# Attention scores of two heads at a time, in the two halves of the partitions

## The chip, the cores and the metric

The kernel runs on one core of one Trainium2 chip. The metric is the device time of one execution in microseconds; the time before is the median of three runs.

## The reference, cut to what matters

Two blocks act on x of shape (4, 512, 256), both conditioned on a vector per batch entry. The first is a transformer layer with 16 heads of dimension 16; the second is an S5 state space layer with a feed-forward part. The change touches the attention of the first:

```python
q = (xn @ wq + bq).reshape(B, S, H, hd).transpose(0, 2, 1, 3)
k = (xn @ wk + bk).reshape(B, S, H, hd).transpose(0, 2, 1, 3)
v = (xn @ wv + bv).reshape(B, S, H, hd).transpose(0, 2, 1, 3)
scores = jnp.einsum('bhqd,bhkd->bhqk', q, k) / math.sqrt(hd)
attn = jax.nn.softmax(scores, axis=-1)
out = jnp.einsum('bhqk,bhkd->bhqd', attn, v)
x = residual + (out.transpose(0, 2, 1, 3).reshape(B, S, D) @ wo + bo)
```

with B = 4, S = 512, D = 256, H = 16, hd = 16. Then follow a layer norm, a feed-forward part (1024 wide, gelu), and the second block.

## The kernel before, in words

The program has five instruction streams written out by hand (SP for the DMAs, GpSimd, ScalarE, VectorE, TensorE), tied by semaphores. It first runs the attention of the four batch entries, one frame each, then the feed-forward and S5 frames.

**Precision.** Products run in fp32r, so each operand is split into a high part (rounded to fp32r) and a low part (the rest). For the scores the parts are stacked along the contraction: `SRCQ` and `SRCK` hold high and low parts of q and k for 8 heads (128 features) at a time, `SRCK` a third copy of the high part (`dup_turn`, L544, on GpSimd). `stack` (L416) lets SP place for each head two times 32 rows of q and two times 32 rows of k into `QS` and `KS`: rows 0 to 31 hold q high and low, rows 32 to 63 the same again, against k high and low, then k low and high. Row 64 is zero in both, rows 65 and 66 hold ones in `KS` and the negated row maximum (high, low) in `QS`. Each head has 512 columns of its own.

**A frame** has 16 steps s (L1417 on TensorE). In step s run:
- `scores_for_max` (L1362), 4 products of 65 rows and 512 columns for head s, one for each tile of 128 queries, two at a time into banks 0, 1 and banks 2, 3; VectorE's `row_max` (L1065) takes the maximum over each such pair of banks in one reduction.
- `scores_less_max` (L1374), 4 products of 67 rows for the four heads of a quad and one tile of 128 keys, six steps behind (`LAG`), into banks 4 and 5 in turn; `exps` (L879) has ScalarE take the exponential of each bank (512 columns) as it comes, into `PT`. The product for head j waits until the exponential of head j-2 is done.
- `values` (L1386), 4 fp32 products of 128 rows and 32 output columns, side by side in the array, one step behind the exponentials, into bank 6.
- turns (`turns_of`, L59), pieces of other work that share bank 7 one after the other. The first turn of a step stands between its two halves, a second one behind the value products. LT: transposes for the next batch's layer norm; Q, K, V: projections of 128 features or two tiles (6 products of 512 columns, or 12 of 256); MX: transpose of the maxima of one quad, negated by ScalarE and VectorE, placed by `negmax` (L431); OT, OB: transposes of the outputs; WO: output projection. The table is by batch: a middle one has LT in steps 2 and 3, OT in 3, 7, 11, 15, MX in 0, 4, 8, 12, Q in 5 and 13, K in 6 and 14, OB in 8 and 9, V in 9 and 10, WO in 10 and 11. In steps 9 to 11 a V or an OT is the second turn, behind the value products.

The first half of a step is the products of `scores_less_max` for j = 0, 1 around two products of `scores_for_max`, the second half the same for j = 2, 3 and then the values. All products are recorded at the helper's line, L1252. Frames: "first" (batch 0, whose exponentials begin in step 6), "middle" (batches 1 and 2, one loop body), "last" (batch 3), and "tail", which holds the last six steps of exponentials and values. SP places stacks six heads ahead, in order with the maxima.

```python
def scores_less_max(b, s, j):
    ...
    if not (isinstance(g, int) and g == 0 and j < 2):
        pe.wait_ge(exp_done, 4 * g + (j - 1))
    mm(bank[4 + j % 2], KS[0:P2_ROWS, h, kt * P:(kt + 1) * P], QS[0:P2_ROWS, h, :], True, True)\
        .then_inc(s2_full, 1)
```

## Time and profile before

| what | us |
|---|---|
| median of 3 runs | 563.9 |
| the three runs | 563.9, 563.49, 572.67 |
| span of the profiled execution | 563.4 |
| TensorE busy in it | 525.9 |
| VectorE, ScalarE, GpSimd busy | 385.5, 298.6, 161.6 |

The span runs from the first to the last instruction of the profiled execution. Engines in the rows: PE is TensorE's matmul, PEld its weight load, DVE VectorE, ACT ScalarE, POOL GpSimd, SP the engine that issues DMAs. A matmul's row lasts until its modelled end, so products that follow each other overlap in the rows: what one costs in a stream is the distance between starts. In the timeline equal instructions in a row are merged (x2, x8), with the time from the first start to the last end.

### The profile page before, as it was taken

How to read it: one execution, taken by the hardware profiler on the slowest of the kernel's cores; microseconds unless marked ns; L12 is line 12 of the kernel's file. 1: busy time of each engine (PE TensorE's matmuls, PEld its weight loads, DVE VectorE, ACT ScalarE, POOL GpSimd, SP SyncE). 2: the span in 40 equal slices, each digit the busy share in tenths (PEclk: the TensorE clock that was granted, in tenths of full speed). 3: DMA queues.
4: the chain of work that ended last, by engine and by line, in shares of the span. 5: the costliest groups of instructions: out<-in, count | busy, mean ns of one | idle time of the engine just before them, and what ended most of it. 6: DMA issues, size and time to landing. Idle time of an engine off the chain costs nothing.

```text
span 563.4 us, 9232 instructions
## 1 busy us (share of the span) xinstructions
PE 525.9 (93%) x3004; PEld 378.2 (67%) x3004; DVE 385.5 (68%) x614; ACT 298.6 (53%) x508; POOL 161.6 (29%) x348
## 2 busy tenths in 40 slices
PE   3678999999999999999998899899999979999996
PEld 3366555455654566545643588698988968898986
DVE  2367777767779776777776446977778896646443
ACT  1222667657567665677677545345424743354442
POOL 3026573301003000474831045405142163031200
PEclk9989999789999999999999999999999989999999
DMA  8964446523344432444202320000000000101011
GB/s 209 311 100 67 83 69 124 102 40 52 64 76 68 66 50 47 73 77 77 38 2 76 101 106 1 1 2 0 0 0 1 1 0 2 39 0 37 1 37 38
DMA packets 20898, 31.55 MB, mean 56 GB/s; under 512 B 5440, under 2 KB 11328, under 8 KB 20096
## 3 DMA queue, kind: packets, MB, share of 16 engines
q1 hardware_dynamic: 20864, 31.12, 26.5%
q8 instruction: 19, 0.31, 0.2%
q14 instruction: 15, 0.12, 0.1%
HBM read 11.83 MB, written 2.10 MB: 25 GB/s over the span
## 4 chain that ended last, share of the span: by engine, by line
PE 76%; DVE 11%; ACT 4%; issue 3%; DMA 2%; SPq 1%; POOL 1%; DVEq 0%; ACTq 0%; POOLq 0%
PE bank L1252 50%; PE banks L1252 22%; DVE STK L1076 3%; DMA WRAW<-in_wqkv 2%; PE banks L368 2%; PE bank L1325 1%; DVE XH L361 1%; DVE STAT L343 1%; ACT STK L956 1%; DVE MX L1069 1%; DVE XN L376 1%; ACT PT L887 1%; DVE X L1200 1%; ACT PT L949 1%; SPq L452 1%
## 5 line engine op out<-in xcount | busy, mean ns | idle before, releaser
L1252 PE MATMUL bank<-STK 128*128 128x256 f32 (+1 forms) x1024 | 214.4, 325 | 5.1 <-ACT PT L887 2.8
L1252 PEld LDWEIGHTS bank<-STK 128*128 128x128 f32 (+1 forms) x1024 | 146.5, 191 | 71.1 <-ACT PT L887 49.6
L887 ACT ACTIVATE PT<-bank 128x512 f32<-128x512 f32 x256 | 148.1, 596 | 64.8 <-PE bank L1252 55.4
L1069 DVE TENSOR_REDUCE MX<-banks 128x2 f32<-128x1024 f32 x128 | 154.9, 1218 | 32.7 <-PE banks L1252 32.0
L1252 PE MATMUL banks<-XN,STK 128*128 128x512 f32 x384 | 101.6, 403 | 0.7 <-ACT STK L956 0.4
L1076 DVE TENSOR_TENSOR STK<-PT,STK 128x512 fp32r<-128x512 f32 (+1 forms) x68 | 57.1, 843 | 63.3 <-ACT STK L956 63.2
L949 ACT ACTIVATE PT<-banks,VEC_SB 128x512 f32<-128x512 f32 x64 | 44.1, 689 | 98.7 <-PE banks L1252 96.6
L1252 PE MATMUL banks<-STK 65*128 65x512 f32 x256 | 83.1, 407 | 2.6 <-DMA STK<-SRCK 2.0
L1252 PEld LDWEIGHTS banks<-XN,STK 128*128 128x128 f32 x384 | 69.2, 191 | 16.9 <-ACT STK L956 3.9
L1252 PE MATMUL bank<-PT,AO 128*32 128x512 f32 x512 | 69.9, 619 | 0.0
L1252 PEld LDWEIGHTS banks<-STK 65*128 65x128 f32 x256 | 49.1, 195 | 9.8 <-issue 2.3
L353 POOL TENSOR_SCALAR VE<-MV 128x4 f32<-128x4 f32 x16 | 7.5, 467 | 159.5 <-DVE MV L347 159.5
L956 ACT ACTIVATE STK<-banks,VEC_SB 128x512 fp32r<-128x512 f32 x64 | 43.6, 682 | 0.0
L547 POOL CAST SRCK<-SRCK 128x512 fp32r<-128x512 f32 x7 | 4.3, 611 | 120.8 <-DVE SRCK L1033 120.8
L1252 PE MATMUL bank<-XN,WQ 128*128 128x512 f32 x96 | 27.4, 427 | 7.1 <-DVE XN L376 5.7
L361 DVE TENSOR_SCALAR XH<-X,MV,RSTD 128x256 f32<-128x256 f32 (+1 forms) x64 | 25.6, 462 | 3.6 <-POOL RSTD L355 3.6
L1252 PEld LDWEIGHTS bank<-XN,WQ 128*128 128x128 f32 x96 | 19.5, 206 | 12.7 <-issue 6.1
L806 POOL TENSOR_TENSOR X<-X,AO 128x1024 f32<-128x1024 f32 (+1 forms) x8 | 19.9, 2482 | 23.7 <-DMA AO<-in_c_sw 23.1
L343 DVE BATCH_NORM_STATS2 STAT<-X 128x6 f32<-128x256 f32 (+1 forms) x64 | 22.3, 409 | 4.7 <-DMA X<-in_x 4.3
L1252 PEld LDWEIGHTS bank<-PT,AO 128*32 128x32 f32 x512 | 10.2, 109 | 21.7 <-issue 14.5
L355 POOL TENSOR_TENSOR RSTD<-VE,MINUS_HALF 128x4 f32<-128x4 f32 x16 | 19.6, 1228 | 1.3
L376 DVE TENSOR_TENSOR XN<-XNF,XN 128x512 fp32r<-128x512 f32 x24 | 16.6, 692 | 0.8
(128 smaller groups left out, 538.5 us busy)
## 6 DMA issues: line engine op xcount, KB each, us to landing
STK<-SRCQ SPq DMA_DIRECT2D x128, 64.0 KB, 2.3
STK<-SRCK SPq DMA_DIRECT2D x128, 64.0 KB, 2.3
PT<-in_wmod SPq DMA_DIRECT2D x1, 2560.0 KB, 13.9
X<-in_x SPq DMA_DIRECT2D x4, 512.0 KB, 13.8
WRAW<-in_w SPq DMA_DIRECT2D x2, 1024.0 KB, 4.9
PT<-in_w SPq DMA_DIRECT2D x2, 1024.0 KB, 7.7
out_y<-X SPq DMA_DIRECT2D x8, 256.0 KB, 2.1
WRAW<-in_wqkv SPq DMA_DIRECT2D x1, 768.0 KB, 10.2
```

The source lines that it names most:

```text
L343: op = nc.vector.bn_stats(STAT[:, tt, :], x_tile(b, tt))
L355: nc.gpsimd.tensor_tensor(RSTD[:, :], VE[:, :], MINUS_HALF[:, :], ALU.pow).then_inc(ln_rstd, 1)
L361: op = nc.vector.tensor_scalar(XH[:, tt, :], x_tile(b, tt), MV[:, tt, 0:1], RSTD[:, tt:tt + 1], ALU.subtract, ALU.mult)
L368: op = nc.tensor.transpose(into[:, tt * P:(tt + 1) * P], XH[:, tt, k * P:(k + 1) * P], IDENT[:, :])
L376: nc.vector.tensor_tensor(parts_(1, k), full[:, k, :], parts_(0, k).bitcast(F32), ALU.subtract).then_inc(ready, 1)
L806: g.tensor_tensor(x_batch(b), x_batch(b), bias.unsqueeze(1).to_broadcast([P, TT, D]), ALU.add).then_inc(x_bias, 1)
L887: a.activation(PTV[:, kt, j, :], bank[4 + j % 2], ACT.Exp, scale=SCALE).then_inc(exp_done, 1)
L949: a.activation(HF[:, ft % 2, :], bank[UP_BANK + ft % 2], func, bias=vec(b1, ft))
L956: a.activation(HH[:, ft, :], bank[UP_BANK + ft % 2], func, bias=vec(b1, ft)).then_inc(n["h_hi"], 1)
L1069: v.reduce_max(MX[:, (s // 4) % 2, s % 4, 2 * half:2 * half + 2], PS1[:, 2 * half:2 * half + 2, :], AX_X).then_inc(s1_free, 1)
L1076: return v.tensor_tensor(to, raw, hi.bitcast(F32), ALU.subtract)
L1252: return nc.tensor.matmul(out_, lhsT, rhs, start=start, stop=stop, skip_group_check=True)
```

## The change

Two heads now share their columns: the even head of a pair lies in partitions 0 to 63, the odd one in 64 to 127. A stack has 48 rows, three times 16 (q high, low, high against k high, high, low), without the product of the two low parts and without the zero row; the exponentials' product adds 2 rows for the maximum, so 50. The products of a pair follow each other, each in 64 rows of the array, one in each half, into two different banks. `scores_for_max` now does one tile of 128 queries for both heads of a pair in a turn, over two steps; `scores_less_max` does two heads (banks 4 and 5, now one tensor), and ScalarE takes one exponential over both banks, 1024 columns. The next pair waits until that exponential is done. `SRCQ` gets a third part as `SRCK` has (one more copy on GpSimd, at the start on ScalarE). SP places a head's stack with 2 DMAs of 48 rows instead of 4 of 32, and a quad's negated maxima with 4 DMAs instead of 2. The scores take half of `STK`'s columns, so the feed-forward weights lie behind them.

```diff
-ZERO_ROW, MAX_HI, MAX_LO = 64, 65, 66
-P1_ROWS, P2_ROWS = 65, 67
+PAIRS = H // 2
+HALF = P // 2
+P1_ROWS = 3 * HD
+P2_ROWS = P1_ROWS + 2
...
-        SRCQ = sb("SRCQ", [P, 2, 2, S], F32R)
+        SRCQ = sb("SRCQ", [P, 2, 3, S], F32R)
...
-        MX = sb("MX", [P, 2, 4, TT])
+        MX = sb("MX", [P, 2, 2, 2, TT])
...
-        QS = STK[0:P2_ROWS, 0:H * S].rearrange("p (h t) -> p h t", h=H)
-        KS = STK[0:P2_ROWS, H * S:2 * H * S].rearrange("p (h t) -> p h t", h=H)
+        QS = STK[:, 0:PAIRS * S].rearrange("p (h t) -> p h t", h=PAIRS)
+        KS = STK[:, PAIRS * S:2 * PAIRS * S].rearrange("p (h t) -> p h t", h=PAIRS)
...
-        W1P = STK[:, 0:4096].rearrange("p (s k n) -> p s k n", s=2, k=KT)
-        HH = STK[:, 4096:8192].rearrange("p (f t) -> p f t", f=FT)
-        W2P = STK[:, 8192:12288].rearrange("p (s f n) -> p s f n", s=2, f=FT)
-        HL = STK[:, 12288:16384].rearrange("p (f t) -> p f t", f=FT)
+        HH = STK[:, 0:4096].rearrange("p (f t) -> p f t", f=FT)
+        HL = STK[:, 4096:8192].rearrange("p (f t) -> p f t", f=FT)
+        W1P = STK[:, 8192:12288].rearrange("p (s k n) -> p s k n", s=2, k=KT)
+        W2P = STK[:, 12288:16384].rearrange("p (s f n) -> p s f n", s=2, f=FT)
...
+        PS2 = ctx.enter_context(nc.psum_tensor("banks4_5", [P, 2, 512], F32))
+        PS = [ctx.enter_context(nc.psum_tensor(f"bank{i}", [P, 512], F32)) for i in range(6, 8)]
+        bank = [PS1[:, i, :] for i in range(4)] + [PS2[:, i, :] for i in range(2)] + [p[:, :] for p in PS]
...
+        def rows_of(h, first, last):
+
+            return slice(HALF * (h % 2) + first, HALF * (h % 2) + last)
+
+        def q_stack_of(h, last):
+            return QS[rows_of(h, 0, last), h // 2, :]
+
+        def k_stack_of(h, last):
+            return KS[rows_of(h, 0, last), h // 2, :]
...
-            sp.wait_ge(const_ready, 2)
-            for stacks, row, constant in ((QS, ZERO_ROW, 0), (KS, ZERO_ROW, 0), (KS, MAX_HI, 32), (KS, MAX_LO, 32)):
-                sp.dma_start(stacks[row:row + 1, :, :].bitcast(F32),
-                             ROWS[constant:constant + 1, :].unsqueeze(1).to_broadcast([1, H, S]))\
-                    .then_inc(s_const_rows, 16)
+            sp.wait_ge(const_ready, 1)
+            for half in range(2):
+                sp.dma_start(KS[rows_of(half, P1_ROWS, P2_ROWS), :, :].bitcast(F32),
+                             ROWS[0:2, :].unsqueeze(1).to_broadcast([2, PAIRS, S])).then_inc(s_const_rows, 16)
...
-                alone(sp, src_dup, b * 2 + (o + 1))
+                alone(sp, src_dup, b * 4 + 2 * (o + 1))
                 if positive(b):
-                    alone(sp, exp_done, b * 64 + (16 * (h // 4 + 1) - 64))
-                nc.sync.dma_start(QS[0:32, h, :].bitcast(F32), SRCQ[r:r + HD, o, :, :].bitcast(F32))\
+                    alone(sp, exp_done, b * 32 + (8 * (h // 4 + 1) - 32))
+                nc.sync.dma_start(q_stack_of(h, P1_ROWS).bitcast(F32), SRCQ[r:r + HD, o, :, :].bitcast(F32))\
                     .then_inc(stack_ready[h], 16)
-                nc.sync.dma_start(QS[32:64, h, :].bitcast(F32), SRCQ[r:r + HD, o, :, :].bitcast(F32))\
+                nc.sync.dma_start(k_stack_of(h, P1_ROWS).bitcast(F32), SRCK[r:r + HD, o, :, :].bitcast(F32))\
                     .then_inc(stack_ready[h], 16)
-                nc.sync.dma_start(KS[0:32, h, :].bitcast(F32), SRCK[r:r + HD, o, 0:2, :].bitcast(F32))\
-                    .then_inc(stack_ready[h], 16)
-                nc.sync.dma_start(KS[32:64, h, :].bitcast(F32), SRCK[r:r + HD, o, 1:3, :].bitcast(F32))\
-                    .then_inc(stack_ready[h], 16)
 
             def negmax(q, turn):
 
                 alone(sp, misc_free, turn + 1)
-                for part, row in ((0, MAX_HI), (1, MAX_LO)):
-                    nc.sync.dma_start(QS[row:row + 1, 4 * q:4 * q + 4, :].bitcast(F32),
-                                      NEGMX[:, q, part, :].bitcast(F32)).then_inc(negmax_ready[q], 16)
+                for half in range(2):
+                    for part in range(2):
+                        row = rows_of(half, P1_ROWS + part, P1_ROWS + part + 1)
+                        nc.sync.dma_start(QS[row, 2 * q:2 * q + 2, :].bitcast(F32),
+                                          NEGMX[8 * half:8 * half + 8, q, part, :].bitcast(F32))\
...
             sp.wait_ge(misc_free, 3)
-            for h in range(3):
+            sp.wait_ge(src_dup, 1)
+            for h in range(4):
                 q_stack(h)
             sp.wait_ge(misc_free, 4)
-            sp.wait_ge(src_dup, 1)
-            for h in range(3):
+            sp.wait_ge(src_dup, 2)
+            for h in range(4):
                 k_stack(h)
-            for h in range(3, 6):
+            for h in range(4, 6):
                 q_stack(h)
                 k_stack(h)
             frame(0, "first")
...
-                g.tensor_copy(SRCK[:, o, 2, :], SRCK[:, o, 0, :].bitcast(F32)).then_inc(src_dup, 1)
+                g.tensor_copy(SRCQ[:, o, 2, :], SRCQ[:, o, 0, :].bitcast(F32)).then_inc(src_dup, 1)
+                g.tensor_copy(SRCK[:, o, 1, :], SRCK[:, o, 0, :].bitcast(F32)).then_inc(src_dup, 1)
...
+            act.wait_ge(src_hi, 1)
+            a.activation(SRCQ[:, 0, 2, :], SRCQ[:, 0, 0, :].bitcast(F32), ACT.Copy).then_inc(src_dup, 1)
             turn(3, "K", 0, 0)
             act.wait_ge(src_hi, 2)
-            a.activation(SRCK[:, 0, 2, :], SRCK[:, 0, 0, :].bitcast(F32), ACT.Copy).then_inc(src_dup, 1)
+            a.activation(SRCK[:, 0, 1, :], SRCK[:, 0, 0, :].bitcast(F32), ACT.Copy).then_inc(src_dup, 1)
...
-            def exps(b, s, js):
+            def exps(b, s, two):
 
                 g = 16 * b + (s - LAG)
                 kt = (s - LAG) % 4
-                for j in js:
-                    act.wait_ge(s2_full, 4 * g + (j + 1))
-                    if j == 0 and not (isinstance(g, int) and g < 4):
-                        act.wait_ge(pv_done, g - 3)
-                    a.activation(PTV[:, kt, j, :], bank[4 + j % 2], ACT.Exp, scale=SCALE).then_inc(exp_done, 1)
+                act.wait_ge(s2_full, 2 * g + (two + 1))
+                if two == 0 and not (isinstance(g, int) and g < 4):
+                    act.wait_ge(pv_done, g - 3)
+                a.activation(PTV[:, kt, 2 * two:2 * two + 2, :], PS2[:, :, :], ACT.Exp, scale=SCALE)\
+                    .then_inc(exp_done, 1)
...
+                        exps(b, s, 0)
                     for one in turns[s][0:1]:
                         turn(*one)
                     if has_p2:
-                        exps(b, s, (2, 3))
+                        exps(b, s, 1)
...
-            def row_max(b, s, half):
-
-                n = 32 * b + (2 * s + half)
+            def row_max(b, s, turn_):
+
+                n = 32 * b + (2 * s + turn_)
                 dve.wait_ge(s1_full, n + 1)
-                v.reduce_max(MX[:, (s // 4) % 2, s % 4, 2 * half:2 * half + 2], PS1[:, 2 * half:2 * half + 2, :],
-                             AX_X).then_inc(s1_free, 1)
+                v.reduce_max(MX[:, (s // 4) % 2, :, (s // 2) % 2, 2 * (s % 2) + turn_],
+                             PS1[:, 2 * turn_:2 * turn_ + 2, :], AX_X).then_inc(s1_free, 1)
...
-            def scores_for_max(b, s, half):
-
-                n = 32 * b + (2 * s + half)
-                if half == 0:
-                    pe.wait_ge(stack_ready[s], 64 * b + 64)
-                if positive(b) or 2 * s + half >= 2:
+            def scores_for_max(b, s, turn_):
+
+                n = 32 * b + (2 * s + turn_)
+                pair, qt = s // 2, 2 * (s % 2) + turn_
+                if s % 2 == 0 and turn_ == 0:
+                    for h in (2 * pair, 2 * pair + 1):
+                        pe.wait_ge(stack_ready[h], 32 * b + 32)
+                if positive(b) or 2 * s + turn_ >= 2:
                     pe.wait_ge(s1_free, n - 1)
-                for one in range(2):
-                    qt = 2 * half + one
-                    op = mm(bank[qt], QS[0:P1_ROWS, s, qt * P:(qt + 1) * P], KS[0:P1_ROWS, s, :], True, True)
+                for h in (2 * pair, 2 * pair + 1):
+                    op = mm(bank[2 * turn_ + h % 2], q_stack_of(h, P1_ROWS)[:, qt * P:(qt + 1) * P],
+                            k_stack_of(h, P1_ROWS), True, True)
                 op.then_inc(s1_full, 1)
 
-            def scores_less_max(b, s, j):
+            def scores_less_max(b, s, two):
 
                 g = 16 * b + (s - LAG)
                 q, kt = ((s - LAG) // 4) % 4, (s - LAG) % 4
-                h = 4 * q + j
-                if kt == 0 and j == 0:
-                    pe.wait_ge(negmax_ready[q], 32 * b + (32 if s >= LAG else 0))
-                if not (isinstance(g, int) and g == 0 and j < 2):
-                    pe.wait_ge(exp_done, 4 * g + (j - 1))
-                mm(bank[4 + j % 2], KS[0:P2_ROWS, h, kt * P:(kt + 1) * P], QS[0:P2_ROWS, h, :], True, True)\
-                    .then_inc(s2_full, 1)
+                pair = 2 * q + two
+                if kt == 0 and two == 0:
+                    pe.wait_ge(negmax_ready[q], 64 * b + (64 if s >= LAG else 0))
+                if not (isinstance(g, int) and g == 0 and two == 0):
+                    pe.wait_ge(exp_done, 2 * g + two)
+                for h in (2 * pair, 2 * pair + 1):
+                    op = mm(bank[4 + h % 2], k_stack_of(h, P2_ROWS)[:, kt * P:(kt + 1) * P], q_stack_of(h, P2_ROWS),
+                            True, True)
+                op.then_inc(s2_full, 1)
...
-                        pe.wait_ge(s_const_rows, 64)
+                        pe.wait_ge(s_const_rows, 32)
                     if has_p2:
                         scores_less_max(b, s, 0)
                     if has_p1:
                         scores_for_max(b, s, 0)
-                    if has_p2:
-                        scores_less_max(b, s, 1)
                     for one in turns[s][0:1] if not turn_first else []:
                         turn(*one)
                     if has_p2:
-                        scores_less_max(b, s, 2)
+                        scores_less_max(b, s, 1)
                     if has_p1:
                         scores_for_max(b, s, 1)
-                    if has_p2:
-                        scores_less_max(b, s, 3)
```

TensorE, first batch, two steps of which the first has K's products as its turn: before, as the program has them (banks 0 to 3 are the maxima's, 4 and 5 the exponentials', 6 the values', 7 the turns').

```order
L1252 MATMUL bank4<-STK 128x512
L1252 MATMUL banks0_3<-STK 128x512 x2
L1252 MATMUL bank5<-STK 128x512
L1252 MATMUL bank7<-XN,WQ 128x512 x6
L1252 MATMUL bank4<-STK 128x512
L1252 MATMUL banks0_3<-STK 128x512 x2
L1252 MATMUL bank5<-STK 128x512
L1252 MATMUL bank6<-PT,AO 32x512 x4
```

The same place after the change:

```order
L1262 MATMUL banks4_5<-STK 128x512 x2
L1262 MATMUL banks0_3<-STK 128x512 x2
L1262 MATMUL bank7<-XN,WQ 128x512 x6
L1262 MATMUL banks4_5<-STK 128x512 x2
L1262 MATMUL banks0_3<-STK 128x512 x2
L1262 MATMUL bank6<-PT,AO 32x512 x4
```

The two products for the exponentials of a half, which stood on both sides of the maxima's, now stand together ahead of them; the number of products is the same.

ScalarE, first batch, the steps with Q's and K's copies, before (PT holds the exponentials):

```order
L887 ACTIVATE PT<-bank5 128x512 [waits s2_full]
L856 ACTIVATE SRCQ<-bank7,VEC_SB 128x512 [waits stack_ready14,stack_ready13,stack_ready15,s1_full,misc_full]
L887 ACTIVATE PT<-bank4 128x512 [waits s2_full]
L887 ACTIVATE PT<-bank5 128x512 [waits s2_full]
L887 ACTIVATE PT<-bank4 128x512 [waits pv_done,s2_full]
L887 ACTIVATE PT<-bank5 128x512 [waits s2_full]
L856 ACTIVATE SRCK<-bank7,VEC_SB 128x512 [waits misc_full]
```

And after:

```order
L897 ACTIVATE PT<-banks4_5 128x1024 [waits pv_done,s2_full]
L865 ACTIVATE SRCQ<-bank7,VEC_SB 128x512 [waits stack_ready14,stack_ready13,stack_ready15,s1_full,misc_full]
L897 ACTIVATE PT<-banks4_5 128x1024 [waits s2_full]
L897 ACTIVATE PT<-banks4_5 128x1024 [waits pv_done,s2_full]
L865 ACTIVATE SRCK<-bank7,VEC_SB 128x512 [waits misc_full]
```

Each two exponentials have become one; Q's copy stands ahead of the exponential of the second half, as before.

## Rows read from the trace of the kernel before

**Rows 1.** the page, part 1: busy us (share of the span) and instructions

```profile
PE 525.9 (93%) x3004; PEld 378.2 (67%) x3004; DVE 385.5 (68%) x614; ACT 298.6 (53%) x508; POOL 161.6 (29%) x348
```

**Rows 2.** busy time by stretch: stretch, length, busy us (count) per engine, PEclk, DMA, GB/s

```profile
57.03:96.25 39.22, 38.66 (x205) 22.55 (x204) 30.15 (x33) 26.55 (x48) 21.66 (x86) 1.00 0.49 80
96.25:168.14 71.89, 71.16 (x360) 40.77 (x357) 51.93 (x69) 44.53 (x80) 7.09 (x13) 0.93 0.41 75
168.14:235.80 67.66, 66.33 (x360) 38.69 (x357) 51.61 (x69) 44.36 (x80) 10.18 (x18) 1.00 0.39 63
168.14:187.50 19.36, 18.03 (x99) 8.98 (x95) 17.95 (x31) 13.85 (x25) 4.92 (x7) 1.00 0.34 55
235.80:293.34 57.54, 57.54 (x304) 30.34 (x300) 43.02 (x47) 40.27 (x74) 35.07 (x126) 1.00 0.29 48
293.34:299.54 6.20, 5.46 (x29) 1.74 (x25) 4.75 (x13) 4.45 (x9) 2.16 (x2) 1.00 0.02 4
```

**Rows 3.** timeline of PE, a plain step: start us, us, engine line op, form, count

```profile
242.46 0.50 PE L1252 MATMUL bank<-STK 67*128 67x512 f32 x1
242.79 0.63 PE L1252 MATMUL banks<-STK 65*128 65x512 f32 x2
...
244.44 0.41 PE L1252 MATMUL bank<-STK 67*128 67x512 f32 x1
244.78 1.07 PE L1252 MATMUL bank<-PT,AO 128*32 128x512 f32 x8
245.77 0.50 PE L1252 MATMUL bank<-STK 67*128 67x512 f32 x1
```

**Rows 4.** timeline, a score product that waits for an exponential

```profile
280.39 1.31 ACT L887 ACTIVATE PT<-bank 128x512 f32<-128x512 f32 x2 [1.22 <-PE bank L1252]
...
281.76 0.19 PEld L1252 LDWEIGHTS bank<-STK 67*128 67x128 f32 x1 [0.18 <-ACT PT L887]
```

**Rows 5.** groups by form: line engine op, count | busy us, mean ns | idle before

```profile
L887 ACT ACTIVATE PT<-bank 128x512 f32<-128x512 f32 x256 | 148.1, 596 | 64.8 <-PE bank L1252 55.4
...
L973 ACT ACTIVATE SRCK<-PT 128x512 fp32r<-128x512 f32 x8 | 4.9, 632 | 12.1 <-DVE PT L1181 12.1
...
L982 ACT ACTIVATE STK<-PT 128x1024 fp32r<-128x1024 f32 x2 | 2.0, 1070 | 0.0
...
L1252 PEld LDWEIGHTS bank<-PT,AO 128*32 128x32 f32 x512 | 10.2, 109 | 21.7 <-issue 14.5 <-ACT PT L887 7.2
```

**Rows 6.** timeline, a step with Q's products in its first half

```profile
188.54 1.54 PE L1252 MATMUL bank<-XN,WQ 128*128 128x512 f32 x6
...
189.92 0.40 PE L1252 MATMUL bank<-STK 67*128 67x512 f32 x1
...
190.36 0.69 ACT L856 ACTIVATE SRCQ<-bank,VEC_SB 128x512 fp32r<-128x512 f32 x1 [1.02 <-PE bank L1252]
...
190.95 1.07 ACT L887 ACTIVATE PT<-bank 128x512 f32<-128x512 f32 x2
```

**Rows 7.** timeline of PE, steps with V, WO and OT

```profile
206.92 1.69 PE L1252 MATMUL bank<-WQ,XN 128*128 128x256 f32 x12
208.45 0.40 PE L1252 MATMUL bank<-STK 67*128 67x512 f32 x1
...
209.39 1.99 PE L1252 MATMUL bank<-WO,AO 128*128 128x256 f32 x8
211.04 0.59 PE L1252 MATMUL bank<-STK 67*128 67x512 f32 x1
...
219.61 0.66 PE L1325 MATMUL bank<-IDENT,AO 128*128 128x128 f32 x4
220.02 0.48 PE L1252 MATMUL bank<-STK 67*128 67x512 f32 x1
```

**Rows 8.** busy time by stretch, around the fall of the clock in the second batch

```profile
102.00:106.40 4.40, 3.73 (x21) 1.90 (x20) 3.90 (x7) 2.64 (x6) 4.32 (x7) 1.00 0.60 99
106.40:116.70 10.30, 10.30 (x36) 5.04 (x35) 6.45 (x10) 4.73 (x8) 0.45 (x1) 0.50 0.35 56
```

38 lines of the change are left out of this document (15 added, 23 removed).

## The prediction

> **What bounds the kernel now.** The page comes first: TensorE is busy for 525.9 of 563.4 us [rows 1]. A share over the whole span says little about the attention part, so the next view is the busy time by stretch [rows 2]: from 57 to 293 us TensorE is busy practically throughout (66.33 of 67.66 us in the middle batch that starts at 168.14), ScalarE 44.36, VectorE 51.61. One stretch differs: in steps 0 to 4 of a middle batch (168.14 to 187.50) VectorE is busy 17.95 of 19.36 us, with layer norm and splits beside the row maxima. There VectorE sets the pace, elsewhere TensorE's instruction stream does.
>
> The timeline of TensorE then shows a plain step (two score products of each kind in either half, then the value products) [rows 3]: 3.31 us. A product of 512 columns starts 0.23 us after the one ahead; the first behind a wait or behind the value products takes 0.34 (242.46 to 242.79), since its weights are not in yet; the last waits 0.10 more for the change to 32-column tiles (0.34 from 244.44 to 244.78); the value products take 1.00. So a second half is 0.34 + 0.47 + 0.33 + 1.00 = 2.14 us of TensorE work. The value products also show what tiles do: 8 fp32 products of 512 columns in 1.00 us, less than the 8 x 0.23 that even one pass each would take in a row, so four tiles side by side do run together.
>
> **The exponential's loop.** Before, banks 4 and 5 take turns: ScalarE reads one while TensorE fills the other. After, both are filled, read by one exponential, and filled again: nothing overlaps. The handoff is read where a product waited for ScalarE [rows 4]: two exponentials end at 281.70 (280.39 + 1.31), the weight load starts at 281.76 (0.06), the product ends 0.50 after such a load (the 0.50 of rows 3), and the next exponential starts 0.03 later. The one of 1024 columns is not in the trace. Two copies of ScalarE from SBUF are: 1070 ns for 1024 columns, 632 for 512 [rows 5]; the difference, 0.44, on top of 0.60 for the exponential gives 1.03 us (bounds: 0.94, two starts 0.47 apart, as the 1.07 for two of them leaves [rows 6], and 1.20, two whole ones).
>
> The pair's second product ends later than the first by an unknown offset. Lower bound 0.02: the 512 weight loads of the value products last 109 ns each but cover only 10.2 us together, 0.02 each [rows 5], so loads of different tiles overlap too. Upper bound 0.23: the tiles don't overlap. I take 0.05, near the row of the tiles, with some more for loads of 128 columns instead of 32. The loop is 0.06 + 0.50 + 0.05 + 0.03 + 1.03 = **1.67 us**, twice a step.
>
> The Trainium skill ("TensorE: Matmul & The Clock Gate", Part 3: Packing small matmuls) has products in different row groups start about 4 ns apart, and the same with one increment on the last. By it the loop would be 1.62 us; the trace of before has column tiles only, which agree in kind.
>
> **The change part by part.** TensorE's part of a half becomes: pair for exponential 0.34, pair for maximum 0.23 (0.33 where the array's tiling changes behind it), then the value products 1.00: second half 0.34 + 0.33 + 1.00 = 1.67, which happens to equal the loop. A turn (an inserted piece of other work) with full rows in the first half costs 0.34 + 0.33 + turn + 0.10 for the change back. This 0.10 twice is what the pairs add: the padding row that made the old stacks 65 rows is gone, and with it full-row mode throughout. The Trainium skill ("TensorEngine Tiling (Array Packing)", Key Properties) says that a change of tiling mode drains the array; the 0.10 ahead of the value products agrees.
>
> By kind of step:
> - Plain, or with a short turn (MX, OT, OB) hidden in the first half: 2 x 1.67 = 3.34 against 3.31 before. Nothing is gained; what TensorE saves turns into waiting for ScalarE. Queued behind the second pair's new wait stand the pair for the maximum, the value products and the turns; VectorE's row maximum comes by as much later in the step, and has the time.
> - Q in the first half: Q's products take 1.38 (188.54 to 189.92) [rows 6]. First half 0.34 + 0.33 + 1.38 + 0.10 = 2.15. Then ScalarE must first do Q's copy: it started 0.44 after the next score product (190.36 against 189.92), so about 0.34 after it now, and the exponential follows 0.59 behind (190.95), ends at 0.34 + 0.59 + 1.03 = 1.96, handoff 0.06: 2.02. Step 4.17. K's copy has no such waits: the last of six products ends 0.16 after the next product's start (188.54 + 1.54 against 189.92), 0.06 with the 0.10 between, so the copy starts at 0.09: the exponential ends at 1.71, handoff 0.06, 1.77; step 3.92. The pair 8.09.
> - V (1.53, 206.92 to 208.45), WO (1.65, 209.39 to 211.04), OT behind the value products (0.41, 219.61 to 220.02) [rows 7]. V behind the value products: second half 1.67 + 1.53 = 3.20. WO: first half 0.67 + 1.65 + 0.10 = 2.42. V in the first half (first batch): 0.67 + 1.43 (by the 1.53 less its 0.10 change) + 0.10 = 2.20.
>
> Middle batch, 67.66 before: steps 0 to 4 VectorE-bound, between 17.95 and 19.36; I take 18.9, near what they take now, as the row maxima stay as many and of the same form. Steps 5, 6: 8.09. Steps 7 to 9: 3.34 + 3.37 (an MX behind the values, 0.03 assumed) + 1.67 + 3.20 = 11.58. Steps 10, 11: 2.42 + 3.20 + 2.42 + 2.08 (1.67 + 0.41) = 10.12. Steps 12 to 15: 3.34 + 8.09 + 3.34 = 14.77. Sum 63.46: **4.2 us less, twice**.
> First batch from its step 6 (39.22): 3.9 (K) + 5 x 3.34 + 2 x 3.87 + 8.09 = 36.4: **2.8 less**. Last batch (57.54): 14 x 3.34 + (2.42 + 1.67) + (2.42 + 2.08) = 55.35: **2.2 less**. Tail, exponentials and values only, 3.10 a step now (6.20 for two): 3.34, four such steps: **1.0 more**; the other two hold more work.
>
> Costs put at nothing, with their cover. The second copy of a source on POOL delays a stack DMA by one copy, against more than a step of slack. SP's queue: 2 stack DMAs a head instead of 4, 4 for the negated maxima instead of 2: per quad 8 + 4 against 16 + 2, so SP gets shorter, and nothing on TensorE's path waited for it but once at the start. Without that cover a late maximum would stall the first product of a quad. The start (SP places the first two heads' stacks with 6 DMAs, in place of 8 for the first head alone) gains between 0 and 1.5; what follows also waits for ScalarE's other copies there, so 0.5. The feed-forward part, past 313 us, keeps its instructions; W1P moves off the scores' columns, for which nobody waited.
>
> Sum: 0.5 + 2.8 + 8.4 + 2.2 - 1.0 = 12.9. Span 563.4 - 12.9 = 550.5; the median of the runs is 0.5 above the span, so **551.0 us**, 2.3% faster. About 67 halves hang on the loop (12 in the first batch, 9 in each middle one, 29 in the last, 8 in the tail), so 0.1 us in it is 6.7 us in the time: exponential 0.94 gives 545, 1.20 gives 562.
>
> **Rivals.**
> *The loop is dear, the tiles still overlap* (offset near 0.23 from serial weight loads, or a slow 1024-column exponential): 67 x 0.18 = 12 us back, some 563, no change. For it: no row shows weight loads of 128 columns overlapping. Against: the value products' loads do.
> *Slower: the row tiles run one after the other.* Then TensorE's second half is 0.57 + 0.57 + 1.00 = 2.14 again and the first waits for a loop of 1.85, so a plain step takes 3.99 against 3.31. First batch +4.5, middle +4.8 each, last +8.7, tail +3: 26 more, some 589. The gain is gone once a half costs 0.19 more (12.9 / 67), and here both halves do (1.85 and 2.14 against 1.67). Against it: the column tiles in rows 3.
> *The clock.* Just before 106.4 us TensorE was busy 3.73 of 4.40 us, with two short gaps; then the granted clock was 0.50 (1.2 of the two levels 1.2 and 2.4 GHz) for 10.3 us [rows 8]. That batch took 71.89 against 67.66: 4.2 us for one such stretch. After the change each plain step has gaps like these. Five or six more stretches cost 21 to 25: 572 to 576. Against it: the tail, 5.46 busy of 6.20, stays at 1.00 [rows 2].
> *VectorE bounds more than steps 0 to 4*: at 51.61 a batch it lies 12 under 63.5, so its in-order waits would have to cost more than now: 556 or so.
>
> **How the numbers follow.** Forecast (540 to 560) 0.5; dear loop or VectorE 0.15; clock 0.2; serial 0.15. The measurement tells about 2% from no change, and that is 552.6 here, within the forecast's own range: 0.36 of its 0.5 lie below, and some 0.05 of the second lie there too. Faster 0.41, no change 0.35 (0.14 + 0.09 + 0.12), slower 0.24 (0.15 + 0.09). The range runs from 539 (cheap loop and exponential) to 580, which leaves out the serial case.
>
> **What would show it.** Right: 128 exponentials of 128x1024 at about 1.03 us; two products of a pair starting within 0.05; TensorE waiting for ScalarE ahead of most second pairs; plain steps 3.3 to 3.4 us, steps 10 and 11 down from 11.6 to about 10.1. Wrong: pair starts 0.2 apart; plain steps near 4; several stretches at clock 0.50; stretches in which TensorE waits for stack or maximum DMAs.

## The result, and the profile after

The changed kernel takes 558.4 us (median of 20 runs, 555.8 to 562.5) against 565.2 of the kernel before beside it. Runs of one kernel differ by their granted clock, and where the slow ones are left out, as in every ratio here, the time is 0.992 of that before (95% interval 0.990 to 0.994): 0.8% faster. The forecast was 551.0 us and 2.3% faster.

The busy time by stretch of the kernel after, cut at the places of [rows 2] (columns as there: stretch, length, busy time and count of each engine, TensorE's granted clock, DMA share, GB/s):

```profile
54.16:92.63 38.47, 34.26 (x206) 14.88 (x204) 30.06 (x33) 23.86 (x28) 22.77 (x88) 0.96 0.46 82
92.63:157.37 64.74, 57.87 (x360) 26.35 (x356) 51.44 (x69) 40.35 (x48) 8.21 (x15) 1.00 0.35 56
157.37:222.13 64.76, 57.85 (x360) 26.27 (x356) 51.41 (x69) 40.26 (x48) 10.35 (x20) 1.00 0.33 50
222.13:279.17 57.04, 46.93 (x305) 17.92 (x302) 43.73 (x47) 36.43 (x42) 36.06 (x126) 1.00 0.24 36
279.17:299.25 20.08, 14.33 (x79) 5.21 (x75) 11.08 (x26) 12.21 (x14) 2.57 (x2) 0.83 0.16 54
299.25:315.00 15.75, 12.62 (x56) 7.02 (x57) 5.50 (x10) 7.72 (x11) 0.00 (x0) 0.78 0.24 73
```

Beside the forecast's terms, all in us of the profiled executions:

| stretch | before | forecast | after |
|---|---|---|---|
| start, to the exponentials of step 6 | 57.03 | 56.5 | 54.16 |
| first batch from there | 39.22 | 36.4 | 38.47 |
| middle batch 1 | 71.89 | 67.7 | 64.74 |
| middle batch 2 | 67.66 | 63.46 | 64.76 |
| last batch | 57.54 | 55.35 | 57.04 |
| tail | 16.74 | 17.7 | 20.08 |
| feed-forward and S5 | 253.32 | 253.3 | 256.45 |
| span | 563.4 | 550.5 | 555.7 |

The table already tells where to look: the second middle batch is off by 1.3 at an undisturbed clock, the last by 1.7, and the tail with what follows by 5.5, at clocks of 0.83 and 0.78 where the kernel before had 1.00 in its tail and in the 20 us behind it. The start and the first middle batch made up 5.3 of it; the latter since the half-clock stretch of [rows 8] did not come back, which the sum had kept. That the time still lies within the forecast's 540 to 560 is in part the luck of these two.

A plain step of the kernel after on TensorE's timeline (start, time, engine, line, operation, what ended the idle time ahead of it), against [rows 3]; the transpose for MX fits into the first half's wait:

```profile
222.13 0.74 PE L1262 MATMUL banks<-STK 50*128 50x512 f32 x4
222.83 0.27 PE L1330 MATMUL bank<-IDENT,MX 128*16 128x128 f32 x1
223.75 0.73 PE L1262 MATMUL banks<-STK 50*128 50x512 f32 x4 [0.65 <-ACT PT L897]
224.42 1.06 PE L1262 MATMUL bank<-PT,AO 128*32 128x512 f32 x8
225.41 0.74 PE L1262 MATMUL banks<-STK 50*128 50x512 f32 x4
```

Four products that took 0.23 apart now take 0.66 to 0.67 in all with the change to the value products: the row tiles run side by side. The loop is 223.75 - 222.13 = 1.62 (forecast 1.67), the second half 1.66 (forecast 1.67), the step 3.28 (forecast 3.34, before 3.31). And ScalarE, by timeline, then TensorE at Q, at the WO turn and at step 10 of the last batch:

```profile
222.68 1.02 ACT L897 ACTIVATE PT<-banks 128x1024 f32<-128x1024 f32 x1 [0.64 <-PE banks L1262]
```

```profile
176.99 1.65 PE L1262 MATMUL bank<-XN,WQ 128*128 128x512 f32 x6
178.57 0.74 PE L1262 MATMUL banks<-STK 50*128 50x512 f32 x4
...
197.07 1.99 PE L1262 MATMUL bank<-WO,AO 128*128 128x256 f32 x8
198.99 0.73 PE L1262 MATMUL banks<-STK 50*128 50x512 f32 x4
...
256.81 0.73 PE L1262 MATMUL banks<-STK 50*128 50x512 f32 x4 [1.34 <-DMA STK<-NEGMX]
```

Q now costs 1.58 to the next score product (178.57 - 176.99), against 1.38 [rows 6]; WO 1.92 against 1.65 [rows 7]; and once TensorE waits 1.34 us for the DMAs of the negated maxima.

### The profile page after: what moved, and what is told of

It reads as the page before. It is cut to its first block, busy times and chain, and to the rows that moved or that the text cites. A ratio compares the mean times of both kernels' runs of the same rounds, so it can differ in the third digit from the quotient of the medians.

```text
span 555.7 us, 8919 instructions
## 1 busy us (share of the span) xinstructions
PE 489.9 (88%) x3004; PEld 328.8 (59%) x3004; DVE 384.1 (69%) x614; ACT 283.9 (51%) x381; POOL 166.4 (30%) x354
## 4 chain that ended last, share of the span: by engine, by line
PE 65%; DVE 13%; ACT 12%; issue 5%; DMA 2%; POOL 1%; SPq 1%; DVEq 0%; ACTq 0%; POOLq 0%
PE banks L1262 39%; PE bank L1262 24%; ACT PT L897 8%; DVE STK L1087 3%; PE banks L382 2%; DVE MX L1080 2%; DVE STAT L357 1%; DVE XH L375 1%; ACT STK L967 1%; DVE XN L390 1%; DMA PT<-in_wmod 1%; DVE XN L388 1%; DVE X L1210 1%; ACT PT L960 1%; DMA STK<-SRCK 1%
## 5 line engine op out<-in xcount | busy, mean ns | idle before, releaser
L1262 PE MATMUL banks<-STK 128*128 128x256 f32 (+2 forms) x1280 | 200.0, 353 | 31.9 <-ACT PT L897 25.5
L1262 PEld LDWEIGHTS banks<-STK 128*128 128x128 f32 (+2 forms) x1280 | 139.1, 189 | 105.3 <-ACT PT L897 73.4
L897 ACT ACTIVATE PT<-banks 128x1024 f32<-128x1024 f32 x128 | 130.9, 1022 | 75.1 <-PE banks L1262 74.5
L1262 PE MATMUL banks<-XN,STK 128*128 128x512 f32 x384 | 102.9, 407 | 0.7 <-ACT STK L967 0.4
L1087 DVE TENSOR_TENSOR STK<-PT,STK 128x512 fp32r<-128x512 f32 (+1 forms) x68 | 55.8, 824 | 64.6 <-ACT STK L967 64.5
L555 POOL CAST SRCQ<-SRCQ 128x512 fp32r<-128x512 f32 x7 | 4.3, 612 | 109.6 <-DVE SRCK L1044 109.6
L1262 PE MATMUL bank<-XN,WQ 128*128 128x512 f32 x90 | 24.9, 412 | 1.6 <-DVE SRCQ L1044 1.6
L1262 PEld LDWEIGHTS bank<-XN,WQ 128*128 128x128 f32 x90 | 16.2, 191 | 8.9 <-issue 3.6
L382 PE MATMUL banks<-IDENT,XH 128*128 128x128 f32 x96 | 14.4, 299 | 3.7 <-DVE XH L375 3.7
L1262 PEld LDWEIGHTS bank<-WQ,XN 128*128 128x128 f32 x96 | 13.1, 207 | 5.4 <-issue 3.3
```

What stands on the lines that cost most here:

```text
L382: op = nc.tensor.transpose(into[:, tt * P:(tt + 1) * P], XH[:, tt, k * P:(k + 1) * P], IDENT[:, :])
L897: a.activation(PTV[:, kt, 2 * two:2 * two + 2, :], PS2[:, :, :], ACT.Exp, scale=SCALE)\
L1087: return v.tensor_tensor(to, raw, hi.bitcast(F32), ALU.subtract)
L1262: return nc.tensor.matmul(out_, lhsT, rhs, start=start, stop=stop, skip_group_check=True)
```

## The experiments

Theories: **A**, the single exponential's loop ate what the row tiles saved; **B**, changes of the array's tiling around the turns; **C**, the granted clock; **D**, the late maxima. A number behind the letter (A2, A3) is a later form of the same theory. Line numbers are those of each kernel; a line of dots in a diff stands for lines left out.

**One half of the change at a time.** e1 gives each bank its own exponential again:

```diff
-                a.activation(PTV[:, kt, 2 * two:2 * two + 2, :], PS2[:, :, :], ACT.Exp, scale=SCALE)
...
+                for j in (2 * two, 2 * two + 1):
+                    act.wait_ge(s2_full, 4 * g + (j + 1))
...
+                    a.activation(PTV[:, kt, j, :], bank[4 + j % 2], ACT.Exp, scale=SCALE).then_inc(exp_done, 1)
...
```

and each product of a pair waits for the exponential of its own bank only.

> The changed kernel with one exponential of 512 columns for each of the two banks again; each product of a pair waits for the exponential of its own bank only. Stacks, row tiles and the order of the products stay. Theory A (the single exponential over both banks ate the gain: two products, one exponential, nothing overlapped, 1.62 us in a first half that holds 0.74 us of products): a first half without a turn falls from 1.62 to 1.2 to 1.3 us (two exponentials of 0.60), the second half stays at 1.66 (products), a plain step falls from 3.28 to 2.85 to 2.95. About 33 such first halves outside the stretches that VectorE bounds (9 in the first batch, 5 in each middle one, 10 in the last, 4 in the tail): 0.37 x 33 = 12 us, some 546 us, against 558.4 of the changed kernel. Theory B (the gain was eaten by the array's change between 64-row tiles and full rows around the turns): the time stays within 2 us of 558, and since the second product of a pair now starts up to 0.6 us behind the first it may be slower.

Measured: 558.3 us (ratio 0.990, 0.986 to 0.994), as much as the changed kernel. Theory A in this form fell, and the timeline of e1 says why:

```profile
226.24 0.73 PE L1262 MATMUL banks<-STK 50*128 50x512 f32 x4
227.43 1.21 PE L1262 MATMUL banks<-STK 50*128 50x512 f32 x4 [0.46 <-ACT PT L898]
228.57 1.07 PE L1262 MATMUL bank<-PT,AO 128*32 128x512 f32 x8
229.56 0.73 PE L1262 MATMUL banks<-STK 50*128 50x512 f32 x4
```

The first half did fall to 1.19 (226.24 to 227.43), as expected. But the second half's four products now take 1.14 instead of 0.67, since the pair's second product waits for bank 5 and the pair for the maxima stands behind it in order: 1.14 + 0.99 = 2.13, 3.32 in all. The wait moved from one half into the other.

e2 is the other half alone, on the full-row stacks of before:

```diff
                     if has_p2:
                         scores_less_max(b, s, 2)
+                        scores_less_max(b, s, 3)
                     if has_p1:
                         scores_for_max(b, s, 1)
-                    if has_p2:
-                        scores_less_max(b, s, 3)
...
```

with the same in the first half (products 0 and 1), and with `exps` as in the changed kernel.

> The kernel before with the other half of the change alone: full-row stacks of 65 and 67 rows, but the two products for banks 4 and 5 stand together and one exponential of 1024 columns reads both. Theory A: the loop is 0.06 handoff + 0.50 product + 0.23 second product + 0.03 + 1.02 exponential = 1.84 us in a first half, and the second half needs 0.34 + 0.23 + 0.23 + 0.23 + 0.10 + 1.00 = 2.1 us of TensorE: a plain step of 3.95 to 4.0 against 3.31, and 585 to 590 us in all, 25 more than before; so the row tiles by themselves are worth about 30 us and the single exponential costs most of that. Rival (the loop has slack, since the turns and the row maxima fill it): plain steps below 3.6, 575 us or less.

Measured: 630.3 us in one run, at a mean clock of 0.89. Where the clock was full the step is what was expected:

```profile
267.61 1.18 PE L1254 MATMUL banks<-STK 67*128 67x512 f32 x4
269.45 1.20 PE L1254 MATMUL banks<-STK 67*128 67x512 f32 x4 [0.66 <-ACT PT L888]
270.58 1.06 PE L1254 MATMUL bank<-PT,AO 128*32 128x512 f32 x8
271.58 0.72 PE L1254 MATMUL banks<-STK 67*128 67x512 f32 x2
```

1.84 and 2.13, 3.97 in all (the prediction's serial rival: 3.99). The 40 us beyond the expected 585 to 590 go with a low clock, here between 100 and 300 us of its span; no run tells how much of them it explains:

```profile
100.00:200.00 100.00, 95.90 (x425) 53.43 (x429) 66.93 (x94) 50.31 (x59) 12.31 (x21) 0.83 0.37 66
200.00:300.00 100.00, 96.04 (x425) 51.88 (x421) 59.97 (x66) 48.90 (x57) 18.20 (x76) 0.82 0.34 56
```

**The array's tiling, measured by itself.** e3 adds to the end of TensorE's program (8 times each) `whole(4); tiled(2)` and `short(4); tiled(2)`: full-row products in turn with two pairs of 48 rows, whose operands nobody changes any more.

> The changed kernel with a sequence of products for TensorE alone behind its last frame, no waits in it: 24 full-row fp32r products of 512 columns; 12 pairs of 48-row products; 8 times 4 full-row products and 2 pairs; 8 times 4 fp32 products of 256 columns and 2 pairs; value-like products in four column tiles alone, and with 2 pairs between them; full-row products and column tiles in turn. If a change of the array's tiling costs only the 0.10 us of my sum, a group of 4 full-row products (0.92) and 2 pairs (0.46) takes about 1.58 (1.38 and two changes of 0.10). Theory B wants 0.15 to 0.2 at each change: 1.7 to 1.8 us, and as much more around the fp32 products. A pair alone should take 0.23 if the two halves run side by side, 0.46 if they don't. About 40 us more in all.

Its timeline with fp32 products, and its weight loads with fp32r ones:

```profile
576.60 1.99 PE L1262 MATMUL bank<-X 128*128 128x256 f32 x8
578.52 0.73 PE L1262 MATMUL banks<-STK 48*128 48x512 f32 x4
579.18 1.99 PE L1262 MATMUL bank<-X 128*128 128x256 f32 x8
...
624.30 7.17 PE L1262 MATMUL bank<-X 128*128 128x256 f32 x32
631.13 1.28 PE L1262 MATMUL banks<-STK 128*128 128x512 f32 x4
```

```profile
553.65 5.09 PEld L1262 LDWEIGHTS banks<-STK 128*128 128x128 f32 x23 [2.40 <-DVE X L1210]
...
559.32 2.61 PEld L1262 LDWEIGHTS banks<-STK 48*128 48x128 f32 x24 [0.35 <-issue]
562.28 0.77 PEld L1262 LDWEIGHTS banks<-STK 128*128 128x128 f32 x4 [0.35 <-issue]
563.41 0.30 PEld L1262 LDWEIGHTS banks<-STK 48*128 48x128 f32 x4 [0.36 <-issue]
564.08 0.76 PEld L1262 LDWEIGHTS banks<-STK 128*128 128x128 f32 x4 [0.37 <-issue]
```

Twelve pairs take about 11 distances in 2.5 us, 0.227 a pair: as long as one product, so the halves overlap fully. Full rows: 0.22 a product. A round of 4 products and 2 pairs takes 564.08 - 562.28 = 1.80, of which 0.89 + 0.45 are work: 0.46 for the two changes. With fp32: 579.18 - 576.60 = 2.58, less 1.71 (6.83 / 4) and 0.45: 0.42. So a change costs 0.21 to 0.23 either way. On the pairs' side (0.66 for 0.45 of work) that is what the sum had, 0.34 + 0.33 = 0.67; on the side of the full rows (1.92 for 1.71) the sum had 0.10. Theory B holds for the way back to the pairs. (The run was 100 us longer than the changed kernel, not 40: fp32 products have two rows each in the trace and take 0.43. Only the size of the added piece was misjudged.)

**The late maxima.** e4 puts MX ahead of OB in step 8 of the last batch:

```diff
+    if last:
+        steps[8] += [("MX", 0, 1)]
     if not first:
         steps[7] += [("OT", -1, 3)]
         steps[8] += [("OB", -1, 0)]
...
```

> The changed kernel, but in step 8 of the last batch the turn MX stands ahead of OB instead of behind it and the value products. Theory D: TensorE's wait of 1.34 us for the DMAs of the negated maxima at step 10 of the last batch goes: 1.0 to 1.4 us less, 557. Rival: another wait takes its place, under 0.5 us.

Measured: 557.7 us in four runs (ratio 0.984, 0.978 to 0.990), too few for 1 us. By place it is clear: the wait is gone, and from the first WO of the second middle batch to that of the last it takes 257.77 - 198.31 = 59.46 against 257.48 - 197.07 = 60.41.

**Where the value products stand.** After e1 I thought (A2) that the value products belonged into the first half (`values(b, s)` moved there, ahead of the turn):

```diff
+                    if has_pv:
+                        values(b, s)
                     for one in turns[s][0:1] if not turn_first else []:
                         turn(*one)
...
```

e7 has it with the single exponential, e8 with two, e9 with MX first as well, e10 on the kernel before.

> The changed kernel (one exponential for both banks) with the value products moved from behind the second half's pairs into the first half, behind its two pairs and ahead of the turn. Theory A2 (the split exponential alone gained nothing because TensorE's second pair stands in a fixed order ahead of the work that could cover the exponentials; the value products belong under the first half's exponentials): with the joint exponential the loop of 1.62 us still binds both halves, so a plain step stays at 3.24 to 3.3 and steps with a turn of Q, K or WO get longer (first half 0.66 + 1.00 + 1.6 = 3.3, second 1.62: 4.9 against 4.2): 560 to 570 us. Rival (the order matters by itself, the loop does not): a plain step of 2.5 to 2.9 and under 545 us.

> Both edits together: one exponential of 512 columns a bank, each product waiting for its own bank, and the value products in the first half. Theory A2: TensorE needs 2.11 us in a plain step (0.66 + 1.00 + 0.45), ScalarE 2.3 (four exponentials in 2.27), VectorE 2.45 (two maxima of 1.22), so a plain step falls from 3.28 to 2.5; about 7 us in the first batch, 5 to 6 in each middle one, 11 to 14 in the last, 2 to 3 in the tail: 30 less, 525 to 530; waits for the DMAs of the negated maxima (chain of some 5 us against two steps of 2.5) may give 5 to 10 of it back: 525 to 540. Theory B (changes of the array's tiling eat the gain): nothing of that, 555 to 560.

> The same with one more edit: in the last batch's step 8 the turn MX stands ahead of OB, not behind it and behind the value products. Theory D (the chain of the negated maxima, transpose, two copies, four DMAs, is late there): the wait of TensorE for the DMA at step 10 of the last batch, 1.34 us in the changed kernel and more with shorter steps, goes: 1 to 2 us less than e8. Rival: another wait takes its place, no difference over 0.5 us.

> The kernel before with the value products in the first half alone; stacks of full rows, one exponential a bank. If the order of the work is what gains, a plain step falls below 3.1 here too. Theory A2 says that the row tiles make it worth anything: TensorE's own work is 3.31 of 3.31 us in a plain step of before, so it stays at 3.3 and the time within 1% of 565.

Measured: 581.2, 580.8 (ratio 1.024), 581.3 (1.027) and 573.6 us. Theory A2 fell: in e8 a plain step takes 3.33 (249.69 to 253.02), as in e1, since the two halves follow each other in a ring; one holds 1.66 of TensorE work and the other 0.66, whichever comes first. And the long half now also holds the turns, and TensorE waits for the DMAs of the negated maxima in seven places, 6.0 us in all. In e9 these waits are 4.5 us, and its time is no lower than that of e8, where 1 to 2 us less were expected. So the place that the change gave the values, away from the turns, was the better one. e10 was expected within 1% of before and took 1.6% more in its one run; why was not followed up.

**The order inside a half.** e13 (A3) splits the exponential and goes back to before's order: product for bank 4, the two for the maxima (odd head, even head), product for bank 5.

```diff
                     if has_p2:
-                        scores_less_max(b, s, 1)
+                        scores_less_max(b, s, 2)
                     if has_p1:
                         scores_for_max(b, s, 1)
+                    if has_p2:
+                        scores_less_max(b, s, 3)
...
```

> The split exponential, with the four score products of a half in the order of before again: one for bank 4 (rows 0 to 49), the two for the maxima (odd head, even head), one for bank 5 (rows 64 to 113). Each product still has a neighbour in the other row tile. Theory A3 (in the first experiment each second product of a pair stood waiting for the exponential of bank 5, and the pair for the maxima and the value products queued behind it: 1.2 in the first half, 2.13 in the second, 3.32 in all): now the two products for the maxima run inside that wait, so a plain step falls from 3.32 to 3.0 to 3.1, and about 33 such steps give 7 to 10 us: 549 to 552. Rival (two products that aren't issued as a pair no longer run side by side): a half's four products take 0.9 instead of 0.66, plain steps of 3.4 to 3.6, 565 us or more.

```profile
231.95 0.73 PE L1262 MATMUL banks<-STK 50*128 50x512 f32 x4
233.13 0.99 PE L1262 MATMUL banks<-STK 50*128 50x512 f32 x4 [0.45 <-ACT PT L898]
234.05 1.07 PE L1262 MATMUL bank<-PT,AO 128*32 128x512 f32 x8
235.04 0.73 PE L1262 MATMUL banks<-STK 50*128 50x512 f32 x4
```

The step is 3.09; four products still take 0.73 where nothing holds them, so they need not be issued as pairs. 553.2 us, ratio 0.978 (0.972 to 0.985), in four runs.

e11 also cuts the value products in two by columns, one part in either half; e12 does only that to the changed kernel.

```diff
-                    op = mm(PV[32 * j:32 * (j + 1), :], VA[:, o, kt, 4 * (q % 2) + j, :], PTV[:, kt, j, :],
-                            kt == 0, kt == TT - 1)
+                    op = mm(PV[32 * j:32 * (j + 1), at], VA[:, o, kt, 4 * (q % 2) + j, :], PTV[:, kt, j, at],
+                            kt == 0 and part == 0, kt == TT - 1)
...
```

> The same, and the value products cut in two by columns: 256 of the 512 queries in the first half of a step, 256 in the second, so that either half has 0.45 of value work. Theory A3 (what held the plain step at 3.3 in every version is that ScalarE's work is spread evenly, 1.14 a half, while TensorE's is 0.66 in one half and 1.66 in the other, and a product can only be issued in order): both halves come to about 1.25 to 1.35 us (0.45 for the four score products, 0.24 and 0.11 for the changes to column tiles and back, 0.44 for the values), a plain step to 2.5 to 2.7: 5 us less in the first batch, 3 to 4 in each middle one, 10 to 12 in the last, 2 in the tail, 530 to 538; waits for the negated maxima may give back up to 8. Rival (the tiling changes, two more a step, or VectorE eat it): plain steps of 3 and above, 550 to 560.

> The changed kernel with its single exponential and its pairs, and only the value products cut in two as in the run before. If the single exponential's loop (1.62 us, twice a step) is what binds, a plain step stays at 3.24 to 3.3, and the steps with turns gain or lose a few tenths: 555 to 565 us. If it isn't, the plain step falls to 2.6 to 2.9 as with the split one, and the time below 545.

The plain step of e11, and the wait at step 10 of its last batch:

```profile
232.01 0.73 PE L1262 MATMUL banks<-STK 50*128 50x512 f32 x4
232.66 0.64 PE L1262 MATMUL bank<-PT,AO 128*32 128x256 f32 x8
233.23 0.94 PE L1262 MATMUL banks<-STK 50*128 50x512 f32 x4
234.11 0.64 PE L1262 MATMUL bank<-PT,AO 128*32 128x256 f32 x8
234.68 0.74 PE L1262 MATMUL banks<-STK 50*128 50x512 f32 x4
...
262.92 0.81 PE L1262 MATMUL banks<-STK 50*128 50x512 f32 x4 [1.55 <-DMA STK<-NEGMX]
```

2.67 us, as expected, yet 558.8 us in all (0.987). Batches with turns lose it: a middle one takes 65.9 from WO to WO (205.41 - 139.51) against 63.15 in e13, at a clock of 1.00 in both; by my reading since each step has two more changes of tiling and the turn's half holds value work too. TensorE also waits 3.9 us for the DMAs of the maxima, in four places, and the mean clocks of e11's runs are low, 0.955 to 0.979. e12: halves of 1.62 and 1.71, so the single exponential's loop does bind there, and 570.3 us in one run, over the expected 555 to 565.

**The clock.** e6 puts one or two pairs of products that nobody reads into the first halves of the first five tail steps, e15 two into all six; e18 is e15 again. The edit of e15:

```diff
+                    if kind == "tail" and s < 6:
...
+                        for h in (0, 1, 0, 1):
+                            mm(bank[2 + h], q_stack_of(h, P1_ROWS)[:, 0:P], k_stack_of(h, P1_ROWS), True, True)
```

> The changed kernel with one or two pairs of products that nobody reads (into banks 2 and 3, from the stacks of the first pair of heads) in the first halves of the first five tail steps, where TensorE waits about 0.9 us for ScalarE; nothing else changes, and the output is the same. Theory C (TensorE's gaps in the tail bring its granted clock down to 0.50 there and at the start of the feed-forward part): the tail goes from 20.1 back to about 17 us, both stretches go, 3 to 6 us less: 552 to 555. Rival (the clock falls for reasons that the gaps of these steps don't set, here or there from run to run): within 1.5 us of 558.4 and as many stretches at 0.50 as without.

> The changed kernel with two pairs of unread products in the first half of all six tail steps. Theory C2 (TensorE's granted clock falls to 0.50 late in the tail and at the start of the feed-forward part since the row tiles leave TensorE with larger gaps there than before: 2.74 to 3.67 busy of 5.00 us against 4.14 and more): the stretch goes or comes later, at most one of 3 us is left between 280 and 315, and the mean clock rises by 0.003 to 0.006 against the changed kernel beside it, 1.5 to 3 us less. Rival (what precedes the stretch is not this gap): the same clock and the same time within 1 us, as in e6_fill_tail, with the stretch still at the start of the feed-forward part.

> e15_fill_more once more, since four runs are few. If the unread pairs work on the clock: about half of the runs again above 0.985, the median 554 to 557 us. If the two at 0.991 were chance: none above 0.985, 558 to 560.

> The changed kernel once more, beside the next two on one chip, so that they are compared with it directly and its granted clock from run to run is seen. 556 to 562 us, mean clock 0.97 to 0.985, the longer runs at the lower clock, some 0.4 us for each 0.001.

e6: 558.0 (ratio 0.990, 0.984 to 0.995), no gain that shows. e16, the changed kernel again: 560.3 us, ratio 0.996 (0.992 to 0.999), spans of 553.4 to 559.9 at mean clocks of 0.985 down to 0.970, 0.4 us for each 0.001. e15, on the same chip: 555.6, ratio 0.988 (0.980 to 0.996, which overlaps that of e16); e18, on another chip: 555.2, ratio 0.978 (0.972 to 0.983). Of the ten runs of these two, five had a mean clock of 0.988 to 1.000 (spans 548.6 to 552.7); of the 32 of the changed kernel none was above 0.985.

The profiled executions of e15 and e18 are not among those five (0.977 both). In that of e15 the fall at 287 is gone, and the tail takes 298.23 - 280.43 = 17.80 us, against 20.08 in the kernel after (279.17 to 299.25). But the lower level comes all the same, later, where at most one stretch of 3 us was expected:

```profile
285.00:290.00 5.00, 3.85 (x26) 1.23 (x26) 4.21 (x7) 3.14 (x4) 1.99 (x1) 1.00 0.17 41
...
295.00:300.00 5.00, 3.60 (x20) 1.17 (x16) 4.86 (x8) 3.44 (x4) 0.00 (x0) 0.76 0.00 0
300.00:305.00 5.00, 4.85 (x16) 2.31 (x16) 0.88 (x1) 1.12 (x2) 0.00 (x0) 0.55 0.01 3
```

The traces of e6 and e18 show the same. So filling these gaps put the fall off in all three; that it takes it away rests on the clocks of the five runs and on e17 below.

**The best version.** e14 is e13 with MX first, e17 is e14 with the unread pairs.

> The split exponential and the interleaved products of e13_interleaved, and MX ahead of OB in step 8 of the last batch. Theory A3 and D together: 8 to 10 us less than the changed kernel by the plain steps (3.09 against 3.28) and 1.0 to 1.5 by the wait for the negated maxima (1.51 at step 10 there): 547 to 551 us, a ratio of 0.970 to 0.978 to the kernel before. Rival (the seven microseconds of one look were its clock, 0.987): within 3 us of the changed kernel beside it.

> e14_interleaved_mx with the unread pairs of e15_fill_more in the first halves of the six tail steps. If these pairs keep the granted clock up late in the tail (two of four runs of e15 had a mean clock of 0.991, none of 32 runs of the changed kernel was over 0.985), the mean clock is 0.98 to 0.99 and the time 546 to 549 us, against 550.9 without them. If not: 550 to 552.

e14: 550.9 us, ratio 0.981 (0.976 to 0.987), beside 560.3 of the changed kernel on one chip; from WO to WO the last batch takes 56.93 against 58.15 in e13. e17: 545.8 us, ratio 0.966 (0.961 to 0.971), mean clocks 0.976 to 0.989, on another chip than e14, whose clocks are 0.969 to 0.981. Without unread products one run of e13 was at 0.987 and one of e8 at 0.988. The tail of e17 by busy time, at full clock throughout:

```profile
270.00:280.00 10.00, 9.36 (x56) 3.63 (x54) 8.56 (x19) 7.26 (x16) 2.56 (x2) 1.00 0.01 2
280.00:290.00 10.00, 9.15 (x59) 4.08 (x59) 5.34 (x11) 7.44 (x14) 0.00 (x0) 1.00 0.30 105
```

## Why the prediction was off

Three terms failed: the change of tiling back to the pairs was sized too small, the late maximum was put at nothing, and so was a lower clock in the sum. Five runs of each kernel had a mean clock of 0.985: those of before span 562.2 to 564.0 us, those of the changed kernel 553.4 to 555.0. So at one clock the change gives some 8.8 of the forecast 12.9 us, and the 0.8% of the result are some 4.5 us: about half of what is missing is that the changed kernel runs at lower clocks (0.968 to 0.985, the kernel before at up to 1.000).

- **The loop and the overlap were right.** 1.62 for 1.67, exponential 1.02 for 1.03, a pair's row 0.50, as long as one product's was, so its two start together; plain step 3.28 for 3.34; steps 0 to 4 of a middle batch 18.95 for 18.9 (157.37 to 176.32), VectorE-bound. The serial rival falls with e3; e2 shows the step that it would have given, 3.97.
- **The step that failed first: "the 0.10 for the change back".** I had read 0.10 ahead of the value products and used it for every change. The way into the pairs came as forecast (two pairs and the change 0.67); the way back costs 0.21 to 0.23 (e3). Turns therefore end later: Q by 0.20, WO by 0.27 more than before. Steps 10 and 11 took 11.09 (196.21 to 207.30), forecast 10.12. Of the 0.97 us between, 0.59 are the ways back from WO, V and OT beyond what the sum had, and 0.38 a wait that the sum did not have: VectorE empties the bank of the turns until 197.01 (it began at 196.32), and WO starts at 197.07, 0.19 after the pairs were done, in step 11 the same. The other steps came 0.05 to 0.14 over (steps 5 and 6: 8.23 for 8.09), so the middle batch is 64.76, not 63.46. The Trainium skill ("TensorEngine Tiling (Array Packing)", Key Properties) says that a change of tiling mode drains the array; the trace agrees in kind and gives the 0.22.
- **A cover that was gone.** I named the late maximum as what would stall a quad's first product, and put it at nothing. In step 8 of the last batch MX stands behind OB, and there is no V to lengthen steps 9 and 10: 1.34 us. e4 and e14 take it away. The prediction counted what SP has to do in all, 12 DMAs a quad against 18, and not the chain of one quad's maxima, which now has four DMAs where it had two. SP's rows for one such group, before (in step 12 of the last batch) and after (in step 8 of it):

```profile
282.31 1.17 SPq L435 DMA_DIRECT2D STK<-NEGMX  x2
...
252.91 2.73 SPq L446 DMA_DIRECT2D STK<-NEGMX  x4
```

  That is 1.56 us more of issuing, longer than the wait of 1.34; in the kernel before TensorE had no idle time at this place. No run placed the maxima with two DMAs, so the share of the two causes is open.
- **The clock was a term, not only a rival.** I held that the tail stays at full clock since it was at 1.00 before with 5.46 of 6.20 us busy. After, its products take less and its waits are longer, 1.11 and 1.12 against 0.45 us, on TensorE's timeline of the kernel after:

```profile
284.03 0.49 PE L1262 MATMUL banks<-STK 50*128 50x512 f32 x2 [1.12 <-ACT PT L897]
284.46 1.07 PE L1262 MATMUL bank<-PT,AO 128*32 128x512 f32 x8
285.74 0.50 PE L1262 MATMUL banks<-STK 50*128 50x512 f32 x2 [0.21 <-ACT PT L897]
287.35 0.80 PE L1262 MATMUL banks<-STK 50*128 50x512 f32 x2 [1.11 <-ACT PT L897]
288.08 1.93 PE L1262 MATMUL bank<-PT,AO 128*32 128x512 f32 x8
```

  From 287.35 it runs at the lower level (value products 1.93 instead of 1.07), and again from 300.86: tail 2.4 over the forecast, the part behind it 3.1. With the gaps filled the tail was 17.80 (e15), close to the forecast 17.7, so its 2.4 are the clock. That the gaps bring the fall is likely and not fully shown: filling them put it off in three traces, and the runs of e15, e18 and e17 reach higher clocks, yet e6 gained nothing. The stretch in the first batch (0.96) and the shorter start, 2.3 better than forecast, were not tried.
- **Chances.** The clock rival was priced for five or six stretches (572 to 576) at 0.2; one or two more than before was the case that came, and stood in no sum.
- **Where the gain of the row tiles went.** They save TensorE 0.48 us in a second half (0.66 for what took 0.34 + 0.47 + 0.33 = 1.14). With the single exponential a half can't be shorter than 1.62, and the second was 1.66 anyway: nothing for a plain step, as forecast: the first half, 3.31 - 2.14 = 1.17 before, lost what the second gained. Two exponentials in the order of pairs give nothing either (e1); interleaved they give 0.2 a step (e13).
